# Two blocks of attention and feed-forward on one core: other routing groups, shorter ternary weights, and GpSimd's roots in another order in the first batch

### What is the reference?

```python
# x: (16, 128, 128); cond (16, 64): a null key and a null value; 16 heads of 64
x = x + L0_ffn(L0_cond(x))      # attention with l2norm q, k and a relative bias; a ternary FFN
x = x + L1_ffn(L1_cond(x))      # attention with a bias table; top-2 of 8 experts

def L0_ffn_ref(x, ...):
    def ternary_quant(w):
        scale = 1.0 / jnp.clip(jnp.mean(jnp.abs(w)), 1e-05)
        wq = jnp.clip(jnp.round(w * scale), -1.0, 1.0) / scale
    ...
def L0_cond_ref(x, ...):
    xn = ln(x, g_norm)
    q = l2norm(q) * q_scale;  k = l2norm(k) * k_scale       # 1 / sqrt of sums of squares
    sim = einsum('bhid,bjd->bhij', q, k) * 8.0 + attn_bias  # causal and key masks follow
    out = softmax(sim) @ v
    return ln(out @ Wout, g_out)

def L1_ffn_ref(h, ...):                                    # 2048 tokens, CAP = 320 (drop mode)
    probs = jax.nn.softmax(x @ gate_w.T + gate_b, axis=-1)
    topk_prob, topk_idx = jax.lax.top_k(probs, 2)
    for c in range(2):
        oh = jax.nn.one_hot(topk_idx[:, c], 8)
        pos = cumsum(oh, axis=0) - 1        # at the token's own expert
        keep = pos < CAP
        buf_idx = where(keep, idx * CAP + pos, n_slots)
        xbuf = zeros.at[buf_idx].set(x)     # scatter of token rows
        ytok = (relu(xb @ W1 + b1) @ W2 + b2)[buf_idx]
        y = y + ytok * (prb * keep)
```

### Which lines change?

The groups go from 7, 4, 3 and 2 tiles to 7, 3, 4 and 2. The first scatter is issued one batch sooner (batch 11), so that the later ones each move up by one tile; the second group's routing moves from the last batch to the batches before it; in the last batch the root of tile 13 stands between the two scatters of tile 7, and the third group's routing stands ahead of tile 14's moments. The ternary weights are made by two instructions instead of three. In the first batch POOL takes the roots of batch 1 between the masks.

```diff
-GROUPS = [(0, 7), (7, 11), (11, 14), (14, NB)]
+GROUPS = [(0, 7), (7, 10), (10, 14), (14, NB)]
# POOL
-            def scatter(t, g):
+            def scatter(t, g, choices=range(TOPK)):
...
             def attention_first():
                 def batch(b, i):
                     first, last = no(b, 0), no(b, NB - 1)
+                    if not (first or no(b, 1)):
+                        q_rsqrt(b, 1)
                     if not first:
-                        q_rsqrt(b, 1)
                         values_set(0, b, i)
-                    if first:
-                        q_rsqrt(1, 0)
                     if not last:
                         mask_bias(0, b + 1, 0, 1 - i)
                         mask_bias(0, b + 1, 1, 1 - i)
+                        if first:
+                            q_rsqrt(1, 1)
...
                 for u in range(UNITS):
+                    if u == UNITS - 1:
+                        q_rsqrt(1, 0)
                     pool.wait_ge(rel_in[u], 16 * 4)
                     mask_bias(0, 0, u, 0)
...
             def attention_second():
                 def batch(b, i):
-                    t = 2 * (b - NB + 4)
+                    t = 2 * (b - NB + 4) + 1
...
-                    if late:
+                    if no(b, NB - 1):
+                        scatter(t, 1, (0,))
+                    elif late:
                         scatter(t, 0)
...
+                    if not (no(b, 0) or no(b, 1)):
+                        output_rstd(b - 2, i)
+                    if no(b, NB - 1):
+                        scatter(t, 1, (1,))
+                    if no(b, NB - 5):
+                        scatter(0, 0)
                     if late and not no(b, NB - 1):
                         scatter(t + 1, 0)
-                    if not (no(b, 0) or no(b, 1)):
-                        output_rstd(b - 2, i)
...
-                for t in range(GROUPS[1][0], GROUPS[1][1] - 1):
+                for t in range(GROUPS[1][0] + 1, GROUPS[1][1]):
                     scatter(t, 1)
+                scatter(GROUPS[2][0], 2)
                 output_rstd(NB - 2, 0)
-                scatter(GROUPS[1][1] - 1, 1)
-                scatter(GROUPS[2][0], 2)
+                scatter(GROUPS[2][0] + 1, 2)
                 output_rstd(NB - 1, 1)
-                for t in range(GROUPS[2][0] + 1, GROUPS[2][1]):
+                for t in range(GROUPS[2][0] + 2, GROUPS[2][1]):
                     scatter(t, 2)
# PE: positions(1, 0) from the last batch to unit 2 of batch 14;
#     positions(2, 1) from behind values(B, 1) to ahead of turn_probs(B, 3, 1)
# ACT: route_exp(1) from batch 14 to batch 13; route_exp(2) ahead of the last weights
# DVE
-                    step(dve.reciprocal(wscale[:], wmean[:]))
+                    step(dve.tensor_scalar(whalf[:, 0, :], wmean[:], 0.5, None, ALU.mult))
+                    step(dve.tensor_scalar(whalf[:, 1, :], wmean[:], -0.5, None, ALU.mult))
-                step(dve.tensor_scalar(tern[:, i, :], flat_w, wscale[:, i:i + 1], 0.5, ALU.mult, ALU.is_gt))
-                step(dve.tensor_scalar(z[:, i, :], flat_w, wscale[:, i:i + 1], -0.5, ALU.mult, ALU.is_lt))
-                dve.tensor_tensor(tern[:, i, :], tern[:, i, :], z[:, i, :], ALU.subtract).then_inc(
-                    s["tern_ready"], 1)
+                step(dve.tensor_scalar(z[:, i, :], flat_w, whalf[:, 1, i:i + 1], None, ALU.is_lt))
+                dve.scalar_tensor_tensor(tern[:, i, :], flat_w, whalf[:, 0, i:i + 1], z[:, i, :], ALU.is_gt,
+                                         ALU.subtract).then_inc(s["tern_ready"], 1)
...
-                        if u == 1 and no(b, NB - 4):
+                        if u == 3 and no(b, NB - 5):
                             route_slots(0)
+                        if u == 0 and no(b, NB - 3):
+                            route_logits(1)
+                        if u == 3 and no(b, NB - 3):
+                            route_top(1)
                         if u == 0 and no(b, NB - 2):
-                            route_logits(1)
+                            route_share(1)
+                        if u == 3 and no(b, NB - 2):
+                            route_positions(1, 0)
+                            route_slots(1)
# last batch of DVE, in its new order
                     biased(n, 0, 1); divide(B - 1, 3); finish(NB - 4, 0)
                     out_stats(1, NB - 3, 1); out_moments(NB - 3, 1)
                     biased(n + 1, 1, 1); divide(B, 0); biased(n + 2, 2, 1); divide(B, 1)
                     finish(NB - 3, 1); route_logits(2)
                     biased(n + 3, 3, 1); divide(B, 2); route_top(2); divide(B, 3)
                     route_share(2); route_positions(2, 1); route_slots(2)
                     out_stats(1, NB - 2, 0); out_moments(NB - 2, 0); finish(NB - 2, 0)
...
```

More of the change, by code:

```diff
@@ L127, in build @@
         wmean = sb("wmean", [P, 2])
-        wscale = sb("wscale", [P, 2])
+        whalf = sb("whalf", [P, 2, 2])
         fb2 = sb("fb2", [P, P])
@@ L654, in scatter @@
                     pool.wait_ge(s["r_pay"], 2 * (g + 1))
-                for c in range(TOPK):
+                for c in choices:
                     held(pool, s[f"slots_out{c}"], 16 * t)
@@ L1067, in batch @@
                             positions(0, 1)
+                        if u == 2 and no(b, NB - 2):
+                            pe.wait_ge(s["q_ready"], 4 * NB)
+                            positions(1, 0)
                         if u == 2 and not first:
@@ L1083, in last_batch @@
                     turn_probs(B - 1, 3, 0)
-                    pe.wait_ge(s["q_ready"], 4 * NB)
-                    positions(1, 0)
                     scores(1, NB - 1, 2, 1)
@@ L1092, in last_batch @@
                     values_pair(B, 1)
+                    positions(2, 1)
                     turn_probs(B, 3, 1)
@@ L1095, in last_batch @@
                     values(B, 1)
-                    positions(2, 1)
                     project(1, NB - 1, 1, False)
@@ L1413, in batch @@
                             route_exp(0)
-                        if u == 1 and no(b, NB - 2):
+                        if u == 1 and no(b, NB - 3):
                             route_exp(1)
@@ L1426, in last_batch @@
                     pair_T(B, 1)
+                    route_exp(2)
                     weights(n + 3, 3)
-                    route_exp(2)
                     weights_T(B, 2, 1)
@@ L1928, in last_batch @@
                     divide(B - 1, 3)
-                    route_top(1)
-                    route_share(1)
+                    finish(NB - 4, 0)
                     out_stats(1, NB - 3, 1)
+                    out_moments(NB - 3, 1)
                     biased(n + 1, 1, 1)
-                    out_moments(NB - 3, 1)
-                    route_positions(1, 0)
-                    route_slots(1)
                     divide(B, 0)
@@ L1938, in last_batch @@
                     divide(B, 1)
-                    finish(NB - 4, 0)
+                    finish(NB - 3, 1)
+                    route_logits(2)
                     biased(n + 3, 3, 1)
-                    finish(NB - 3, 1)
                     divide(B, 2)
-                    route_logits(2)
+                    route_top(2)
                     divide(B, 3)
-                    route_top(2)
                     route_share(2)
+                    route_positions(2, 1)
+                    route_slots(2)
                     out_stats(1, NB - 2, 0)
                     out_moments(NB - 2, 0)
-                    route_positions(2, 1)
-                    route_slots(2)
                     finish(NB - 2, 0)
```

### What does the profiler show before the change?

One profiled execution on the slowest core, in us unless ns is written; L12 is line 12 of the kernel. 1 busy time (PEld: TensorE's weight loads), 2 busy tenths in 40 slices (PEclk: granted clock), 3 DMA queues, 4 the chain that ended last, 5 costly groups with the idle time before them and its releaser, 6 DMA issues.

```text
span 566.4 us, 13764 instructions
## 1 busy us (share of the span) xinstructions
PE 476.7 (84%) x3220; PEld 384.9 (68%) x3220; DVE 407.8 (72%) x2117; ACT 381.0 (67%) x1482; POOL 303.5 (54%) x368
## 2 busy tenths in 40 slices
PE   2777999999999979987899999999997049999930
PEld 1455777777777757767688888987885028878720
DVE  4989999999989986778887877798787203343403
ACT  1568888888888867665888989888885014454410
POOL 4486566746565741785344344433877603555650
PEclk9779999999999999999999999999999659999985
DMA  5361005731100000000012120000111121223118
GB/s 171 94 187 23 21 25 109 155 105 42 45 8 5 6 7 2 0 1 7 6 47 80 43 65 22 8 8 6 38 41 46 47 61 46 82 56 86 35 35 223
DMA packets 54552, 29.67 MB, mean 52 GB/s; under 512 B 19868, under 2 KB 51428, under 8 KB 54500
## 3 DMA queue, kind: packets, MB, share of 16 engines
q1 hardware_dynamic: 48052, 21.67, 15.4%
q0 software_dynamic: 2560, 4.90, 2.6%
q10 hardware_dynamic: 3888, 2.52, 1.5%
HBM read 16.07 MB, written 10.90 MB: 48 GB/s over the span
## 4 chain that ended last, share of the span: by engine, by line
PE 59%; issue 10%; DVE 9%; POOL 8%; DMA 7%; ACT 5%; SPq 1%; ACTq 0%; DVEq 0%; POOLq 0%
PE psS L898 11%; PE psA L959 8%; PE psS L1228 6%; PE psQ L869 4%; PE psO L934 4%; PE psT L916 4%; PE psQ L853 4%; DMA slot_rows<-Y,dest_u 4%; PE psQ L1218 3%; PE psO L924 2%; DVE sc L1660 2%; PE psO L925 2%; POOL wide_buf L645 2%; POOL slot_rows L657 2%; PE psO L1218 2%
## 5 line engine op out<-in xcount | busy, mean ns | idle before, releaser
L1331 ACT ACTIVATE sc<-sc,negmax 128x97 f32<-128x97 f32 (+3 forms) x512 | 179.0, 354 | 22.7 <-DVE negmax L1660 22.1
L645 POOL TENSOR_TENSOR wide_buf<-bias,mask 128x132 f32<-128x132 f32 (+3 forms) x128 | 100.2, 798 | 92.7 <-DVE pn L1675 78.8
L1660 DVE CUSTOM_DVE_ANT_0 sc<-psS,wide_buf 128x97 f32<-128x97 f32 (+3 forms) x512 | 93.6, 239 | 23.5 <-PE psS L898 20.5
L898 PE MATMUL psS<-kk,qT 128*128 128x194 f32 (+3 forms) x512 | 102.1, 320 | 7.8 <-DVE negmax L1660 7.8
L898 PEld LDWEIGHTS psS<-kk,qT 128*128 128x128 f32 x512 | 78.9, 192 | 29.1 <-issue 25.7
L1331 ACT ACTIVATION_READ_ACCUMULATOR sc<-sc,negmax 128x1 f32 x512 | 97.5, 190 | 0.0
L592 POOL TENSOR_TENSOR qrn<-qssc,half 128x9 f32<-128x9 f32 (+1 forms) x32 | 55.5, 1736 | 41.8 <-DVE qssc L1646 41.7
L1675 DVE TENSOR_TENSOR pn<-sc,rsum 128x128 f32<-128x128 f32 (+3 forms) x128 | 64.9, 507 | 6.0 <-DVE rsum L1669 0.2
L959 PE MATMUL psA<-Wo,OT 128*128 128x128 f32 (+1 forms) x496 | 61.9, 278 | 0.5 <-ACT OT L1442 0.5
L959 PEld LDWEIGHTS psA<-Wo,OT 128*128 128x128 f32 x496 | 58.8, 191 | 1.0 <-ACT OT L1442 0.7
L1687 DVE TENSOR_SCALAR OT<-psO,cols 128x512 f32<-128x512 f32 x60 | 44.6, 744 | 2.0 <-PE psO L934 1.8
(11 more groups left out here) (301 smaller groups left out, 998.8 us busy)
## 6 DMA issues: line engine op xcount, KB each, us to landing
slot_rows<-empty SPq DMA_DIRECT2D x2, 1390.0 KB, 10.3
vp_u<-vp SPq DMA_DIRECT2D x128, 8.0 KB
choice_rows<-zero_row SPq DMA_DIRECT2D x8, 256.0 KB, 2.7
wide_buf<-choice_rows SPq DMA_DIRECT2D x8, 256.0 KB, 4.9
xb<-slot_rows SPq DMA_DIRECT2D x14, 139.0 KB, 2.3
vp_u<-vp SPq DMA_DIRECT2D x64, 16.0 KB
eW<-in_L_ffn_W SPq DMA_DIRECT2D x4, 256.0 KB, 3.0
gT<-in_L_ffn_W SPq DMA_DIRECT2D x4, 256.0 KB, 3.1
```

Source lines behind the costliest of these rows:

```text
L645: pool.tensor_tensor(unit_masked(i, u).rearrange("p h e k -> p (h e) k"), unit_bias(layer, u).rearrange("p h e k -> p (h e) k"), mask[laye ...
L898: m = pe.matmul(score_bank(u, h), qT[i][:, h, u].rearrange("p m q -> p (m q)"), kk[i][:, :, 0:w], start=True, stop=True)
L1331: m = act.activation(v, v, ACT.Exp, bias=negmax[:, u, g:g + 1], scale=-1.0, accum_out=psum_row[:, u, g:g + 1])
L1660: dve.tensor_tensor_reduce(sc[u][:, h, e, :], score_bank(u, h)[:, e * WIDTH[u]:(e + 1) * WIDTH[u]], unit_masked(i, u)[:, h, e, :], -1.0, - ...
```

### How long did it take before?

| what | us |
|---|---|
| median of three runs (lowest, highest) | 570.86 (570.67, 571.24) |
| the profiled execution: its own time; its span | 568.13; 566.4 |
| busy in the span: PE, DVE, ACT, POOL | 476.7, 407.8, 381.0, 303.5 |
| first key projection of layer 1's queries in the chain of waits, tiles 13, 14, 15 (PE L869) | 387.33, 398.34, 408.36 |
| DVE, `route_slots` of group 0, from first to last instruction | 393.12 to 395.17 |
| DVE, `route_top` of group 1 (four tiles), from first to last instruction | 421.12 to 422.64 |
| DVE, all of `route_slots` of group 2 done | 436.51 |
| the last scatter's landing in the chain of waits | 456.41 |
| loads of the first expert's rows in the chain | 456.99 to 460.04 |

### Faster or slower?

The kernel now needs 0.63% less time.

The kernel takes 567.03 us (median; 566.78 to 568.29) against 570.67 us (569.95 to 573.71) for the kernel before, timed beside it: ratio 0.9937, 95% interval 0.9917 to 0.9956, that is 3.6 us less, between 2.5 and 4.7. The forecast was 567.0.

What follows compares the result with a forecast made beforehand. Before the experts, POOL's gapless scatters bound the end by issue and landing; the first batch's chain runs through POOL's masks and roots. Routing minus 1.9 and first batch minus 2.0 took 570.86 to 567.0 us, range 564.5 to 569.6.

Steps and rivals of the forecast that it cites:

- one tile less in the gapless run of scatters: POOL before the experts: starting in batch 11 puts one more tile out before attention's masks end, minus 3.0 us.
- the first group's slots: DVE routing: cost about 1 us in batch 12, about 1.5 at the end of batch 11, net plus 0.5.
- the second group's top step: DVE routing moved ahead of the last mask: about 1.2 us for three tiles meets a 0.60 gap, plus 0.6.
- The third group should be ready: Due at tile 10, near 434.5; ready, give or take 0.5, with 3.5 us of routing out of DVE's last batch.
- The net of the routing: Scatters' minus 3.0 us against plus 0.5 for slots and plus 0.6 for the top step: minus 1.9.
- Minus 2.0 us in the first batch: First root fills POOL's 1.18 us wait, second no longer follows four masks, ternary weights lose one instruction: minus 2.0.
- GpSimd's second root: POOL in the first batch: this root should end about 2 us before its 35.79.
- DVE's and PE's order passes that on: After the first batch's second root: its about 2 us earlier end reaches later work, and the shift stays; minus 2.0.
- The strongest way to the other side: Routing delays batches 12 to 15 about 3.5 us, third group late, first batch's gain lost: 571.5 us; slower by over 0.2%: 0.05.

Runs made afterwards that it cites:

- the first batch's part alone: Batch 1's roots between the masks and two-instruction ternary weights, groups and scatters as in the kernel before: 571.23 us, ratio 0.997 against that kernel.
- the routing part: Changed kernel with both roots back in their old places and ternary weights by three instructions again: 570.13 us, ratio 0.9943 against the kernel before.

### Why the sum was right, and which of its steps were not

The kernel became 3.6 us faster (570.67 to 567.03), as the forecast of 3.9 said, and the main cause is the one it named: the indirect DMAs that carry the tiles' rows to the experts' slots start one batch sooner, so that one tile less is left when attention's masks end. With everything of the change but this head start, the kernel took 571.64 us against 572.85 for the kernel before, no better than with the first batch's part alone (571.23). With the routing part, head start included, it took 570.13.

Distances inside a trace size the terms. The eight profiles are: five with the old routing (the kernel before twice, and the first batch's part, its roots and its ternary weights each alone), two with the new routing (the changed kernel and the routing part alone), and one with the new routing and the old start of the scatters. The turned input is ScalarE's copy of a batch's transposed input, with which its attention starts; the last mask is the last one that GpSimd adds to a bias for the attention.

| distance, us | old routing | new, scatters late | new |
|---|---|---|---|
| tile 13's turned input in layer 1 to the last mask | 33.57 to 33.58 | 35.11 | 35.11, 35.11 |
| last mask to the last scatter | 34.55, 35.33, 35.68, 35.39, 34.38 | 34.00 | 30.74, 30.50 |
| sum, mean | 68.64 | 69.11 | 65.73 |

1. Minus 3.0 us for one tile less in the gapless run of scatters behind the attention: right, if a little small. The late start against the new one costs 34.00 minus 30.62 (the mean of 30.74 and 30.50), 3.4 us, with 22 scatters left behind the last mask instead of 20.

2. Plus 0.5 net for the first group's slots, moved to the end of batch 11, and plus 0.6 for the second group's top step, moved ahead of batch 14: 1.53 us were measured for these 1.1, and one term was missing. The slots, the step that works out where each row goes, cost no more in their new place: tiles 13 to 15 came 0.12 us faster (21.41 us between their turned inputs, against 21.53). The top step, in which VectorE picks the two experts of each token, cost what was forecast: from tile 15's turned input to the scores of batch 14's third unit it is 7.83 us instead of 7.27, 0.56 more. What the prediction had at nothing is TensorE's part of the second group's routing, the matmuls that count the rows at each expert, moved from the last batch to a place ahead of batch 14's last unit. They waited 0.67 us for the queries that ScalarE copies, late because the top step had held up the copy of tile 15's values and with it ScalarE, which stood idle 1.53 us. From the third unit's scores to the next work of the attention on TensorE it is 1.84 us instead of 0.75, 1.09 more. The three profiles with the new routing show 1.83 to 1.85, the five others 0.75 or 0.76.

3. The third group should be ready, give or take 0.5 us, when tile 10 is due: it was late; GpSimd stood idle 1.24 us for it in the changed kernel, and 0.63 us with the routing part alone.

4. The net of the routing is nevertheless minus 2.9 (68.64 to 65.73), where minus 1.9 was forecast. The missing term is a credit: with the new order and the late start it is 34.00 us from the last mask to the last scatter, against 35.07 on the mean of the five old profiles (34.38 to 35.68). So about 1.1 of the 1.5 us of delay are given back, in the one profile with that order, which is hardly outside the spread of the old ones. The gain stands at the head of the chain. In the old profiles tile 6's first scatter waited 1.14 to 1.66 us for the landing of tile 5's, which came 4.20 to 4.72 us after its issue; with the new order and the late start it waited 0.46 us, and the landing took 2.49. Two things changed there at once: the last mask comes later, and GpSimd's root now stands ahead of tile 5's scatter. In the kernel before, that scatter was issued at 420.58, while SyncE's copies of the values were still being issued (418.40 to 422.16); in the kernel with the late start it was issued at 425.27, behind them (421.52 to 425.25). Which of these shortened the landing no run here shows.

5. Minus 2.0 us in the first batch: half of it came. GpSimd's second root did end 2 us sooner, as forecast: from ScalarE's first turned input to the root's end it is 26.03, 26.73 and 26.65 us in the profiles of the kernel before (twice) and of the routing part alone, and 24.58, 23.96 and 24.59 in those with the new first batch, 2.1 less on average. (The two profiles of before and after alone show 35.79 against 34.59, only 1.2.) The step that failed is "DVE's and PE's order passes that on". From the root's end to ScalarE's fourth turned input it is 12.17 to 12.55 us in the first three and 13.11 to 13.54 in the others, so about 1.0 of the 2.1 us is lost again. In their new place two of GpSimd's masks run right behind the root, and VectorE's division beside them took 1.49 us in all four profiles with the roots in the new order, against 0.54 or 0.55 in all four with the old one. In the profiles of before and after, VectorE's next maxima come 2.38 us behind the root's end instead of 1.77, which is 0.6 of the loss; the rest lies further on and was not followed. What is left is 1.1 us: from ScalarE's first turned input to its third it is 26.35 us on average with the old first batch (25.91, 26.61, 26.53) and 25.28 with the new one (24.87, 25.49, 25.49), and to the fourth 38.77 and 37.65. The timed run of this part alone (571.23 against 572.85, 0.6 to 2.9 us less) holds both 1.1 and 2.0.

So 1.9 and 2.0 were forecast and 2.9 and 1.1 found, 3.9 and 4.0 in sum, inside the measured 2.5 to 4.7. The routing was underrated by 1.0 and the first batch overrated by 0.9; that the total came out so near the median is the luck of two misses. The strongest way to the other side that the prediction named was in part there: routing ahead of the last mask cost 1.5 us (it feared 3.5), the third group came late, and half of the first batch's gain was lost in the next steps.

### What carries over to other kernels?

In a chain of DMAs that each wait for the one before, a head start of one link was worth one link here, 3.4 us. When a step is moved, price its part on every engine: VectorE's part of the moved routing cost its forecast 0.6 us, and TensorE's part, which the prediction had at nothing, cost 1.1, most of it a wait for a third engine. An earlier end on one engine is worth only what the engines behind it pass on: the root came 2.1 us sooner and 1.1 us was left. And when two executions of one kernel differ by as much as the change, compare distances between two events of a trace over several profiles, not two spans, nor two points of time.

### What did the runs show of the hardware that was not expected?

TensorE's granted clock fell to about 0.5, its 1.2 GHz level, around layer 1's start (between 252 and 265 us) in six of eight profiles, the unchanged kernel's second one among them and its first one not. In the changed kernel TensorE had stood idle 2.22 us until 258.10 and was busy again when the clock fell; in the first profile of the kernel before it stood idle the same 2.22 us until 258.37, and the clock stayed at 1.0. In the six, the distance from layer 1's first turned input to its third is 13.94 to 14.00 us, in the other two 12.85 and 12.87. It makes 1.1 us that come and go with the execution and that a comparison of single profiles would have put down to the change. The six are of two kinds. In the changed kernel, the kernel before's second profile and the one with the roots alone, the slow stretch lies on layer 1's first query projections. In the other three (the late scatters, the routing alone, the ternary weights alone) it lies ahead of layer 1's first turned input, in the feed-forward (252 to 259 us), and ends before that distance begins; there VectorE's two norms of the input, beside a GpSimd instruction that comes later than in the other five, take 2.61 to 2.63 us together instead of 1.03. The windows of the changed kernel; the columns are the busy time of PE, PEld, DVE, ACT and POOL with their instructions, the granted clock, the DMAs' share and GB/s:

```profile
257.00:259.00 2.00, 0.35 (x2) 0.22 (x2) 1.86 (x8) 0.37 (x1) 0.92 (x1) 1.00 0.00 0
259.00:261.00 2.00, 2.00 (x12) 2.00 (x13) 1.36 (x8) 0.44 (x2) 0.59 (x1) 0.64 0.00 0
261.00:263.00 2.00, 2.00 (x12) 2.00 (x11) 1.51 (x2) 0.08 (x1) 2.00 (x4) 0.50 0.01 2
263.00:265.00 2.00, 2.00 (x19) 2.00 (x19) 1.97 (x12) 1.78 (x4) 0.96 (x1) 1.00 0.09 19
```
